# Global attention on one core: the causal pass runs its scores eight steps further behind q and k, the shared PSUM bank is used once per step, and the rotary pass spreads its bursts over steps

## The chip, the cores and the metric

The kernel runs on one NeuronCore of a Trainium2 chip. The metric is the device time of one execution in microseconds (us). Before the change it is 7770.42 us, the median of three runs (7765.85 to 7779.87).

## The reference, cut to what matters

The input `x` has 16 sequences of 512 tokens with 128 channels. Six stages follow one another: a mixture of experts, causal attention, the mixture again, two layers of local attention with a feed-forward net, rotary attention, and two local layers again. The change touches the two global attentions, stages two and five. Both have 16 heads of 8 channels.

```python
# causal: scores clipped to [-100, 100], maximum taken, 1e-8 added to every probability
attn = where(causal, q @ k.T * HD**-0.5, -inf);  a = clip(attn, -100, 100)
e = exp(a - max(a));  p = e / (sum(e) + 1e-6) + 1e-8
x = x + ((p / sum(p)) @ v) @ w_proj.T
# rotary: q and k turned by position, plain softmax
x = x + (softmax(q @ k.T * HD**-0.5) @ v) @ w_proj + b_proj
```

Each attention sees `layernorm(x)` in the causal stage; the rotary stage's layer norm comes without scale and shift from the same helper.

## The kernel before

All 16 sequences stay in SBUF in `X`. One class, `GlobalAttention`, writes both stages, one sequence at a time in a modulo pipeline: a sequence is laid out over steps, and each `body` call of each engine walks 32 steps (`SLOTS`) and does, in every step, what is due then for the sequence before, the present one and the next. Numbers such as `Q = -28` or `O = 44` in the table at lines 1377 to 1389 say at which step of a sequence's own count something is due; taken modulo 32 they say with what it coincides in a running pipeline. All five engines keep their own order written out by hand, and semaphores (`Signal`) alone tie them. An engine works in order: one that waits holds up all that is behind it.

One sequence goes through these parts.

- Norm. VectorE copies `xs`, does four `bn_stats`, seven small operations on the moments (`vector_stats`), GpSimd raises to the power of -0.5 (`Norm.pool`, line 123), and VectorE applies the norm (`vector_apply`).
- q, k, v. TensorE transposes and multiplies in one PSUM bank `m`; ScalarE or VectorE empties it. Every q and k is split into three bf16 parts (`move_part` on ScalarE, `subtract_part` on GpSimd), which SyncE writes to HBM and reads back spread over 72 partitions (`spread`).
- a: first scores. `a_scores` computes scores with queries on partitions into three banks, two tiles per step; VectorE's `top` takes the negated maximum of each. Per four heads (a group, 8 steps) GpSimd splits the maxima into parts (`top_parts`), TensorE transposes them through bank `m` (`transpose_tops`, line 1897), ScalarE copies them out (`take_mT`) and sends them by DMA into rows of q (`spread_top`).
- b: second scores. `b_scores` computes them again with keys on partitions and the maximum subtracted, in three further banks, two tiles per step. Causal: VectorE's `clip` bounds them with `floor` (16 floors per sequence, each a matmul into bank `m` that ScalarE's `take_floor` copies out), and ScalarE takes the exponential. Rotary: ScalarE takes it from PSUM.
- Output. `times_v` sums into bank `o`, `take_o` copies, `transpose_o` brings four blocks of 128 queries into bank `m`. Causal: ScalarE copies a block (`move_o_rows`) and GpSimd's `output` works out the denominator and scales, twelve small operations per block with a power of -1 at line 1512. Rotary: VectorE does it with a reciprocal (line 1624). `transpose_on`, `project` and `result` end the sequence.

Bank `m` thus has 31 uses in a causal sequence of 32 steps: 16 floors, 4 transposed maxima, 4 outputs, and one each for the normed input, q, k, v, the sums of v, the transposed output and the projection. TensorE may use it again only after its reader on another engine is done. Before the change the transposed maxima fall in the same step as a group's last floor (steps 2, 10, 18 and 26), and the first scores of the next sequence begin at step 17 (`A = -15`), seven steps after the third part of k is due (`PARTS[1] + 2 = -22`).

Of the kernel before, what the change touches and what calls it, by code (L numbers as in the profile page):

```python
# [16 lines left out]
ALU = mybir.AluOpType  # L17
# [35 lines left out]
class Norm:  # L53
# [30 lines left out]
    def vector_stats(self, v, g, src):  # L84
        g = g - self.behind
        for b in range(NB):
            v.bn_stats(self.stats[:, b, :], src[:, b, :]).then_inc(self.stats_ready.sem, 1)  # L87

        me, mo = self.stats[:, :, 1], self.stats[:, :, 4]
# [1160 lines left out]
class GlobalAttention:  # L1250
# [10 lines left out]
    def __init__(self, ctx, nc, kind, before=None):  # L1261
# [36 lines left out]
        self.out_step = sig("out_step", NB * 11 - 2 if self.causal else NB)  # L1298
# [6 lines left out]
        if self.causal:  # L1305
# [8 lines left out]
            self.away_ready = sig("away_ready", 1)  # L1314
            self.tables_made = ctx.enter_context(nc.semaphore(kind + "_tables_made"))
# [4 lines left out]
    def emit(self, nc, run, X, W):  # L1320
# [3 lines left out]
        with ExitStack() as ctx:  # L1324
# [23 lines left out]
            den = sb("den", [P, 3, HEADS])  # L1348
# [40 lines left out]
            FLOOR, V_SUM, AWAY = -1, 29, 33  # L1389
# [36 lines left out]
            def _(pl):  # L1426
# [57 lines left out]
                def output(g, b):  # L1484
# [5 lines left out]
                    n0 = 11 * b  # L1490
# [5 lines left out]
                    pl.wait_ge(self.onT_ps.sem, self.onT_ps.at(g, 0))  # L1496
                    pl.wait_ge(self.on_ready.sem, self.on_ready.at(g, b))

# [12 lines left out]
                    pl.wait_ge(self.out_step.sem, self.out_step.at(g, n0 + 6))  # L1511
                    pl.tensor_tensor(d2, d2, number("minus_1"), ALU.pow).then_inc(self.out_step.sem, 1)
                    pl.tensor_tensor(u, vsum[:, 0, :, :], bc(d1), ALU.mult).then_inc(self.out_step.sem, 1)
                    pl.wait_ge(self.out_step.sem, self.out_step.at(g, n0 + 8))
                    if b < NB - 1:
                        pl.tensor_tensor(w, vsum[:, b + 1, :, :], bc(away[:, b, :]), ALU.mult)\
                            .then_inc(self.out_step.sem, 1)
                        pl.wait_ge(self.out_step.sem, self.out_step.at(g, n0 + 9))
                        pl.tensor_tensor(u, u, w, ALU.add).then_inc(self.out_step.sem, 1)
                        pl.wait_ge(self.out_step.sem, self.out_step.at(g, n0 + 10))  # L1520
                        n0 += 2
                    pl.tensor_tensor(w, o, u, ALU.add).then_inc(self.out_step.sem, 1)
                    pl.wait_ge(self.out_step.sem, self.out_step.at(g, n0 + 9))
                    pl.tensor_tensor(on[:, b, :, :], w, bc(d2), ALU.mult).then_inc(self.on_ready.sem, 1)

                def body(g, par, there):
                    for s in range(SLOTS):
                        for d, _ in in_slot(s, STATS):
                            if d in there:
                                n.pool(pl, g + d, W["minus_half"])  # L1530
                        for d, gr in in_slot(s, TOP_PARTS, GROUPS, STEPS):
                            if d in there:
                                top_parts(g + d, later(d, par), gr)
                        for x in range(2):
# [23 lines left out]
            def _(v):  # L1558
                for s in fresh(*n.of_vector, self.xs_ready, self.top,
                               *((self.tops_clipped, self.clipped, self.moved) if causal else  # L1560
# [6 lines left out]
                def stats(g):  # L1567
# [4 lines left out]
                    n.vector_stats(v, g, xs)  # L1572
# [56 lines left out]

                def result(g):  # L1630
# [11 lines left out]
                def body(g, par, there):  # L1642
                    for s in range(SLOTS):
                        if causal and 0 in there:
                            clip(g, s)
# [4 lines left out]
                        for b in range(NB):  # L1650
                            for d, _ in in_slot(s, O[b]):
                                if d in there and not causal:
                                    output(g + d, b)
# [640 lines left out]
```

## Time and profile before

| | before |
|---|---|
| median of three runs | 7770.42 us (7765.85 to 7779.87) |
| the profiled execution's own time | 7780.45 us |
| its span, first to last instruction | 7778.4 us |
| mean granted TensorE clock | 0.910 |
| busy: PE, DVE, ACT, POOL | 6449.0, 5193.6, 3732.1, 3194.1 us |

PE is TensorE (PEld its weight loads), DVE VectorE, ACT ScalarE, POOL GpSimd, SP SyncE. The clock is a share of full speed: 1.00 is 2.4 GHz and 0.50 is 1.2 GHz, and a value between is a mean over a stretch that has both. A stage is found in the trace by the first and last instruction on its tiles: causal from about 766 to 2160 us, rotary from about 4720 to 5920 us. A period is the time from the copy `xs` of one sequence to that of the next.

### The profile page before, as it was taken

To read this page: it belongs to the slowest core of one execution; us is meant where nothing else is said; L and a number is where in the kernel's file an instruction comes from. 1 tells how busy PE (TensorE), PEld (TensorE's weight loads), DVE (VectorE), ACT (ScalarE), POOL (GpSimd) and SP (SyncE) were. 2 spreads that over 40 slices of the span, in tenths; PEclk is the share of its full clock that TensorE was granted. 3 is DMA by queue.
4 is the path that set the end of the run, shared out by engine and by line. 5 is a ranking of instruction groups with operands and counts; after the bars stand their busy time and mean duration, and the time that the engine had idled before them with its cause. 6 is when DMAs were issued, how large, how long until landed. Compare 5 with 4: busy or idle time off the path is not lost. (4 is left out here: it accounts for less than half of the span.)

```text
span 7778.4 us, 129509 instructions
## 1 busy us (share of the span) xinstructions
PE 6449.0 (83%) x43200; PEld 3719.6 (48%) x43200; DVE 5193.6 (67%) x11773; ACT 3732.1 (48%) x9544; POOL 3194.1 (41%) x3308
## 2 busy tenths in 40 slices
PE   7997678788789978887888885999996888878887
PEld 4554344444345545555456652233332555546654
DVE  4555677777645557776577755777765777567775
ACT  2222456555522225555266632666664555446662
POOL 0001244434400007776188832221123777348870
PEclk9999677777789999999999997998888999999999
DMA  1000212112000000000011112221220000101111
GB/s 37 1 1 4 54 37 54 37 39 52 19 15 1 1 24 21 22 20 22 21 24 24 23 25 49 54 48 43 54 54 32 22 22 21 24 20 23 24 23 43
DMA packets 166592, 220.02 MB, mean 28 GB/s; under 512 B 83055, under 2 KB 127802, under 8 KB 160698
## 3 DMA queue, kind: packets, MB, share of 16 engines
q1 hardware_dynamic: 164026, 210.17, 11.4%
q8 instruction: 365, 5.98, 0.3%
q14 instruction: 281, 2.30, 0.1%
q10 hardware_dynamic: 1920, 1.57, 0.1%
HBM read 96.87 MB, written 37.75 MB: 17 GB/s over the span
## 5 line engine op out<-in xcount | busy, mean ns | idle before, releaser
L1037 ACT ACTIVATE loc_probs_s<-loc_s,loc_tops 128x128 f32<-128x128 f32 x2048 | 735.6, 369 | 582.7 <-DVE loc_tops L928 577.4
L801 POOL TENSOR_TENSOR loc_rn<-loc_ss,common_minus_half 128x16 f32<-128x16 f32 x256 | 747.8, 2921 | 242.3 <-DVE loc_ss L882 242.3
L1598 DVE TENSOR_REDUCE rotary_tops<-rotary_a 128x1 f32<-128x512 f32 x1024 | 655.0, 685 | 270.1 <-PE rotary_a L1888 269.2
L1598 DVE TENSOR_REDUCE causal_tops<-causal_a 128x1 f32<-128x128 f32 (+3 forms) x1024 | 469.4, 487 | 345.0 <-PE causal_a L1891 342.9
L821 POOL TENSOR_TENSOR loc_probs_s<-loc_probs_s,loc_rs 128x512 f32<-128x512 f32 x512 | 533.1, 1041 | 317.8 <-DVE loc_rs L932 317.8
L1751 ACT ACTIVATE rotary_pT<-rotary_b 128x512 f32<-128x512 f32 x1024 | 546.4, 603 | 207.0 <-PE rotary_b L1918 206.4
L320 ACT ACTIVATE moe_sg<-moe_g 128x512 f32<-128x512 f32 x448 | 267.6, 597 | 753.1 <-PE moe_u L366 752.7
L260 DVE TENSOR_TENSOR moe_h<-moe_sg,moe_u 128x512 f32<-128x512 f32 x448 | 304.9, 686 | 432.7 <-ACT moe_sg L320 432.7
L123 POOL TENSOR_TENSOR moe_norm_rstd<-moe_norm_veps,common_minus_half 128x4 f32<-128x4 f32 x32 | 32.3, 1009 | 1300.0 <-DVE moe_norm_veps L106 1300.0
L1156 PE MATMUL loc_s<-loc_kT,loc_qT 128*64 128x256 f32 x4096 | 548.5, 391 | 0.0
L364 PE MATMUL moe_g<-moe_hTs,stage_wup 128*128 128x512 f32 (+1 forms) x896 | 485.0, 623 | 38.1 <-DVE moe_h L260 37.9
L1111 PE MATMUL loc_qk<-stage_wqkv,loc_hTs 128*128 128x512 f32 x1024 | 500.6, 613 | 18.0 <-DVE loc_t L901 14.6
L1747 ACT ACTIVATE causal_pT<-causal_pT 128x512 f32<-128x512 f32 (+3 forms) x1024 | 417.0, 462 | 166.6 <-DVE causal_pT L1614 151.5
L893 DVE TENSOR_TENSOR loc_t<-loc_qk,stage_turn_cos_scaled 128x1024 f32<-128x1024 f32 x256 | 313.5, 1225 | 262.6 <-POOL loc_qk_turned L795 231.4
L1918 PE MATMUL causal_b<-causal_q_rows,causal_k_rows 75*128 75x512 bf16 (+3 forms) x1024 | 368.3, 360 | 128.9 <-DVE causal_pT L1614 128.5
L1918 PE MATMUL rotary_b<-rotary_q_rows,rotary_k_rows 75*128 75x512 bf16 x1024 | 422.1, 414 | 48.7 <-ACT rotary_pT L1751 46.7
L1614 DVE SCALAR_TENSOR_TENSOR causal_pT<-causal_b,causal_floor 128x512 f32<-128x512 f32 (+3 forms) x1024 | 450.3, 482 | 16.8 <-PE causal_b L1921 13.7
L1888 PE MATMUL rotary_a<-rotary_k_rows,rotary_q_rows 72*128 72x512 bf16 x1024 | 428.9, 420 | 38.6 <-issue 20.2
L366 PE MATMUL moe_u<-moe_hTs,stage_wup 128*128 128x512 f32 (+1 forms) x896 | 459.5, 594 | 0.0
L1037 ACT ACTIVATION_READ_ACCUMULATOR loc_probs_s<-loc_s,loc_tops 128x1 f32 x2048 | 423.0, 207 | 0.0
L1888 PE MATMUL causal_a<-causal_k_rows,causal_q_rows 72*128 72x128 bf16 (+3 forms) x1024 | 354.8, 348 | 77.2 <-DMA causal_k_rows<-causal_k_held 52.9
L928 DVE TENSOR_REDUCE loc_tops<-loc_s 128x4 f32<-128x512 f32 x512 | 350.0, 684 | 85.7 <-PE loc_s L1156 84.7
(263 smaller groups left out, 15865.7 us busy)
## 6 DMA issues: line engine op xcount, KB each, us to landing
loc_v_early<-loc_vs SPq DMA_DIRECT2D x448, 128.0 KB, 2.3
causal_q_rows<-causal_q_held SPq DMA_DIRECT2D x48, 384.0 KB
causal_k_rows<-causal_k_held SPq DMA_DIRECT2D x48, 384.0 KB
rotary_q_rows<-rotary_q_held SPq DMA_DIRECT2D x48, 384.0 KB
rotary_k_rows<-rotary_k_held SPq DMA_DIRECT2D x48, 384.0 KB
causal_k_held<-causal_parts SPq DMA_DIRECT2D x80, 128.0 KB, 2.9
rotary_k_held<-rotary_parts SPq DMA_DIRECT2D x80, 128.0 KB, 3.8
ffn_shifted<-stage_Y SPq DMA_DIRECT2D x64, 128.0 KB
```

The costliest lines, as they stand in the source:

```text
L364: pe.matmul(gate_bank[u % 2][0:m, :], W["wup"][:, col:col + m], hT[:, par, :], start=True, stop=True)
L366: pe.matmul(up_bank[u % 2][0:m, :], W["wup"][:, col + m:col + 2 * m], hT[:, par, :], start=True, stop=True).then_inc(self.up.sem, 1)
L801: pl.tensor_tensor(rn[:, t, :], ss[:, :], W["minus_half"][:, 0:2 * LH], ALU.pow)\
L821: pl.tensor_tensor(p_, p_, rs[:, k, :].unsqueeze(2).broadcast_to([P, UH, BAND]), ALU.mult)\
L1037: act.activation(probs[:, k % 4, j, :], s_bank[k % 2][:, j * BAND:(j + 1) * BAND], ACT.Exp, bias=top[:, k, j:j + 1], accum_out=sums[:, k, ...
L1111: ins = pe.matmul(qk_bank[:, part], hT[:, par, t * P:(t + 1) * P], wqkv[:, part], start=True, stop=True)
L1156: ins = pe.matmul(by_unit_head(bank)[rows[w], 2 * i:2 * i + 2, :], qT[:, t % 2, a, rows[w]], kT[:, a, :, c:c + BAND], start=False, stop=(i ...
L1598: v.tensor_reduce(tops[:, par, b, h:h + 1], a_bank[a % 3][:, 0:keys], AX.X, ALU.max, negate=True).then_inc(self.top.sem, 1)
L1614: v.scalar_tensor_tensor(out=pT[:, c, j, i, q0:SEQ], in0=b_bank[(2 * s + i) % 3][:, q0:SEQ], scalar=0.0, in1=floor[:, j, q0:SEQ], op0=ALU. ...
L1751: act.activation(p_, b_bank[(2 * s + i) % 3][:, :], ACT.Exp).then_inc(self.probs.sem, 1)
L1888: ins = pe.matmul(bank[:, 0:keys], rep["q"][0:PAIR_ROWS, par, h, b * P:(b + 1) * P], rep["k"][0:PAIR_ROWS, par, h, 0:keys], start=True, st ...
L1918: ins = pe.matmul(b_bank[x % 3][:, q0:SEQ], rep["k"][0:ROWS, par, h, kb * P:(kb + 1) * P], rep["q"][0:ROWS, par, h, q0:SEQ], start=True, s ...
```

## The change

In the causal pass everything from the first scores on is due later relative to q and k: `A` from -15 to -8 while q, k and their parts are due one step later; the second scores, exponentials, `times_v` and floors eight steps later; the outputs one step later, so that their distance to `times_v` shrinks. The transposed maxima get a step of their own (3, 11, 19, 27), three steps after `top_parts`. In a running pipeline the steps modulo 32 are then: maxima 3, 11, 19, 27; normed input 4, q 5, k 6; floors 7 to 10, 15 to 18, 23 to 26 and 31 to 2; v 12; outputs 13, 14, 20, 21; transposed output 28; projection 29; sums of v 30. The waits on bank `m` are rewritten for this order.

GpSimd's power of -1 leaves `output`. VectorE takes a reciprocal instead (`inverse`, one step after the block's transposition), into a double buffer, with a new semaphore: VectorE waits for GpSimd's sixth operation of the block, and GpSimd waits for VectorE before its last.

In both passes the norm's statistics are cut in two (`STATS` two blocks, the next step two blocks and the moments), and `apply` follows one step later in causal, two in rotary. In the rotary pass the normed input, q and k come one step later, k's parts three and v four steps later; GpSimd does `top_parts` ahead of the norm's power.

```diff
-            for b in range(NB):
-                v.bn_stats(...)                    # in vector_stats, all four at once
+    def vector_blocks(self, v, src, blocks):
+        for b in blocks:
+            v.bn_stats(self.stats[:, b, :], src[:, b, :]).then_inc(self.stats_ready.sem, 1)
+    def vector_moments(self, v, g):
...
             if causal:
-                STATS, APPLY, H_T, Q, K, V = -32, -31, -29, -28, -27, -21
-                PARTS = -27, -24
-                O, ON_T, PROJECT = (44, 45, 51, 52), 59, 60
+                STATS, APPLY, H_T, Q, K, V = -32, -30, -28, -27, -26, -20
+                PARTS = -26, -23
+                O, ON_T, PROJECT = (45, 46, 52, 53), 60, 61
             else:
-                STATS, APPLY, H_T, Q, QS, K, KS, V = -32, -31, -29, -28, -27, -26, -25, -21
-                PARTS = -26, -23
+                STATS, APPLY, H_T, Q, QS, K, KS, V = -32, -29, -28, -27, -26, -25, -24, -17
+                PARTS = -25, -20
-            lag = 0 if causal else 8
-            A, TOP_PARTS, TOP_T, MOVE_TOP = -15 + lag, -7 + lag, -6 + lag, -6 if causal else -5 + lag
-            B, EXP, TIMES_V, MOVE_O = -1 + lag, lag, 5 + lag, 11 + lag
-            FLOOR, V_SUM, AWAY = -1, 29, 33
+            MOMENTS = STATS + 1
+            A, B, EXP, TIMES_V, FLOOR = -8 if causal else -7, 7, 8, 13, 7
+            TOP_PARTS, TOP_T, MOVE_TOP, MOVE_O = (0, 3, 3, 20) if causal else (1, 2, 3, 19)
+            V_SUM, AWAY = 30, 41
...
                 def output(g, b):                  # GpSimd, causal
+                    pl.wait_ge(self.inverse.sem, self.inverse.at(g, b))
...
-                    pl.tensor_tensor(d2, d2, number("minus_1"), ALU.pow).then_inc(self.out_step.sem, 1)
...
-                    pl.tensor_tensor(on[:, b, :, :], w, bc(d2), ALU.mult).then_inc(self.on_ready.sem, 1)
+                    pl.wait_ge(self.inverse.sem, self.inverse.at(g, b + 1))
+                    pl.wait_ge(self.onT_ps.sem, self.onT_ps.at(g, 0))
+                    pl.tensor_tensor(on[:, b, :, :], w, bc(den[:, 3 + b % 2, :]), ALU.mult)...
...
+                def inverse(g, b):                 # VectorE, at step O[b] + 1
+                    v.wait_ge(self.out_step.sem, self.out_step.at(g, 10 * b + 6))
+                    v.wait_ge(self.inverse.sem, self.inverse.at(g, b))
+                    v.reciprocal(den[:, 3 + b % 2, :], den[:, 2, :]).then_inc(self.inverse.sem, 1)
...
                 def transpose_h(g, par):
-                    pe.wait_ge(self.mT_ready.sem, self.mT_ready.at(g, (2 if causal else 1) - GROUPS))
+                    pe.wait_ge(self.mT_ready.sem, self.mT_ready.at(g, 1 - GROUPS))
...
                                     # floors, first of a group: what has to have left bank m
+                                    if j == 0:
+                                        pe.wait_ge(self.mT_ready.sem, self.mT_ready.at(i, gr + 1))
+                                    if j == 0 and gr == 0 and 1 in there:
+                                        pe.wait_ge(self.qk_ready.sem, self.qk_ready.at(i + 1, 2))
...
+                                    elif j == 0 and gr == 3:
+                                        pe.wait_ge(self.vsum_ready.sem, self.vsum_ready.at(i, 1))
```

## Rows read from the trace of the kernel before

**Rows 1.** Busy time by stage: stretch, length, engines' busy us (instructions), clock, DMA.
```profile
766.00:2160.00 1394.00, 1057.71 (x7488) 592.89 (x7488) 962.14 (x2386) 771.64 (x1681) 593.77 (x1188) 0.76 0.18 42
...
4720.00:5920.00 1200.00, 1023.77 (x5145) 342.63 (x5144) 809.53 (x1495) 689.44 (x1298) 253.84 (x452) 0.87 0.21 48
```
**Rows 2.** The copy `xs`: count, min/median/max ns, first and last start.
```profile
L1569 DVE TENSOR_SCALAR causal_xs<-X x16: 405/420/421, 767.8 to 1974.5; 128x512 f32<-128x512 f32 x16
L1569 DVE TENSOR_SCALAR rotary_xs<-X x16: 417/418/13709, 4736.9 to 5779.7; 128x512 f32<-128x512 f32 x16
```
**Rows 3.** Busy time as in rows 1, one causal period in the running pipeline.
```profile
1403.09:1485.04 81.95, 66.00 (x468) 37.43 (x468) 59.46 (x150) 48.11 (x106) 35.88 (x74) 0.77 0.18 43
```
**Rows 4.** Waits in that causal period: who <- for whom: us, times, longest.
```profile
DVE causal_tops L1598 <- PE causal_a L1891: 21.0, 32, 3.0
...
PE causal_b L1918 <- DVE causal_pT L1614: 8.3, 9, 3.0
...
PE causal_m L1897 <- POOL causal_topp L1468: 4.7, 2, 2.5
...
PE causal_a L1888 <- DMA causal_k_rows<-causal_k_held: 2.9, 1, 2.9
```
**Rows 5.** Timeline, GpSimd, two output blocks of that stage: start, us, instruction [idle before].
```profile
1435.32 0.22 POOL L1499 TENSOR_TENSOR causal_den<-causal_away,stage_numbers 128x16 f32<-128x16 f32 x1 [7.38 <-ACT causal_o_rows L1688]
...
1437.13 2.91 POOL L1512 TENSOR_TENSOR causal_den<-causal_den,stage_numbers 128x16 f32<-128x16 f32 x1
...
1442.04 0.41 POOL L1524 TENSOR_TENSOR causal_on<-causal_ot,causal_den 128x128 f32<-128x128 f32 x1
```
**Rows 6.** Timeline, VectorE, the same stretch.
```profile
1434.87 1.02 DVE L1598 TENSOR_REDUCE causal_tops<-causal_a 128x1 f32<-128x384 f32 x2
...
1437.18 1.02 DVE L1598 TENSOR_REDUCE causal_tops<-causal_a 128x1 f32<-128x384 f32 x2 [0.76 <-PE causal_a L1891]
...
1440.28 1.15 DVE L1614 SCALAR_TENSOR_TENSOR causal_pT<-causal_b,causal_floor 128x512 f32<-128x512 f32 x2
1441.34 1.28 DVE L1598 TENSOR_REDUCE causal_tops<-causal_a 128x1 f32<-128x512 f32 x2
...
1445.02 0.29 DVE L1598 TENSOR_REDUCE causal_tops<-causal_a 128x1 f32<-128x128 f32 x1 [1.09 <-PE causal_a L1891]
```
**Rows 7.** Rotary's reciprocal on VectorE, all stage: columns as in rows 2.
```profile
L1624 DVE RECIPROCAL rotary_den<-rotary_m x64: 248/257/259, 4921.9 to 5911.9; 128x16 f32<-128x16 f32 x64
```
**Rows 8.** Causal's clip of the maxima on VectorE, all stage.
```profile
L1604 DVE TENSOR_SCALAR causal_tops<-causal_tops x64: 167/175/1176, 828.5 to 2083.4; 128x16 f32<-128x16 f32 x64
```
**Rows 9.** Causal's floors, by line: xcount | busy, mean ns | idle before.
```profile
L1845 PE MATMUL causal_m<-causal_q_rows,causal_ones_rows 75*128 75x512 bf16 x256 | 110.5, 432 | 0.3 <-ACT causal_floor L1737 0.3
```
**Rows 10.** Busy time as in rows 1, three rotary periods one after another.
```profile
5217.73:5291.36 73.63, 67.56 (x321) 22.09 (x320) 49.25 (x95) 43.62 (x82) 13.91 (x28) 0.84 0.21 48
5291.36:5363.24 71.88, 65.80 (x321) 21.53 (x320) 49.11 (x94) 43.62 (x82) 13.91 (x28) 0.86 0.21 49
5363.24:5425.97 62.73, 56.66 (x321) 19.96 (x320) 48.21 (x94) 42.28 (x82) 13.91 (x28) 1.00 0.24 56
```
**Rows 11.** Waits of TensorE in the second of these rotary periods.
```profile
PE rotary_b L1918 <- ACT rotary_pT L1751: 2.8, 4, 1.2
...
PE rotary_m L1897 <- POOL rotary_topp L1468: 1.5, 1, 1.5
...
PE rotary_a L1888 <- DVE rotary_tops L1598: 1.0, 1, 1.0
...
PE rotary_m L1845 <- ACT rotary_mT L1688: 0.6, 1, 0.6
```
**Rows 12.** Timeline, ScalarE, rotary, a step with five tasks beside the exponentials.
```profile
5315.17 0.57 ACT L1688 ACTIVATE rotary_mT<-rotary_m 12x512 bf16<-12x512 bf16 x1
...
5317.12 0.59 ACT L1688 ACTIVATE rotary_vs<-rotary_m 128x512 f32<-128x512 f32 x1
...
5318.12 2.06 ACT L1751 ACTIVATE rotary_pT<-rotary_b 128x512 f32<-128x512 f32 x4
```

More of the change, by code:

```diff
@@ L1296, in __init__ @@
         self.o_ps = sig("o_in_psum", NB)
-        self.out_step = sig("out_step", NB * 11 - 2 if self.causal else NB)
+        self.out_step = sig("out_step", NB * 10 - 2 if self.causal else NB)
         self.on_ready = sig("on_ready", NB)
@@ L1314, in __init__ @@
             self.away_ready = sig("away_ready", 1)
+            self.inverse = sig("inverse", NB)
             self.tables_made = ctx.enter_context(nc.semaphore(kind + "_tables_made"))
@@ L1347, in emit @@
             oT = sb("oT", [P, 2, GROUPS, SEQ])
-            den = sb("den", [P, 3, HEADS])
+            den = sb("den", [P, 5, HEADS])
             on = sb("on", [P, NB, HEADS, HD])
@@ L1533, in body @@
                                 top_parts(g + d, later(d, par), gr)
+                        for d, _ in in_slot(s, MOMENTS):
+                            if d in there:
+                                n.pool(pl, g + d, W["minus_half"])
                         for x in range(2):
@@ L1559, in _ @@
                 for s in fresh(*n.of_vector, self.xs_ready, self.top,
-                               *((self.tops_clipped, self.clipped, self.moved) if causal else
+                               *((self.tops_clipped, self.clipped, self.moved, self.inverse) if causal else
                                  (self.turn, self.biased, self.out_step, self.on_ready))):
@@ L1571, in stats, with rest_of_stats @@
                     v.wait_ge(self.xs_ready.sem, self.xs_ready.at(g, 1))
-                    n.vector_stats(v, g, xs)
+                    n.vector_blocks(v, xs, range(0, NB // 2))
+                def rest_of_stats(g):
+                    n.vector_blocks(v, xs, range(NB // 2, NB))
+                    n.vector_moments(v, g)
                 def turn(g, x, swapped):
@@ L1643, in body @@
                     for s in range(SLOTS):
-                        if causal and 0 in there:
-                            clip(g, s)
+                        for d, k in in_slot(s, EXP, SLOTS):
+                            if d in there and causal:
+                                clip(g + d, k)
                         for d, m in in_slot(s, A, GROUPS * ATOPS // 2):
@@ L1650, in body @@
                         for b in range(NB):
-                            for d, _ in in_slot(s, O[b]):
+                            for d, _ in in_slot(s, O[b] + 1 if causal else O[b]):
                                 if d in there and not causal:
                                     output(g + d, b)
+                                elif d in there:
+                                    inverse(g + d, b)
                         for d, _ in in_slot(s, PROJECT):
@@ L1667, in body @@
                                 stats(g + d)
+                        for d, _ in in_slot(s, MOMENTS):
+                            if d in there:
+                                rest_of_stats(g + d)
                         for d, _ in in_slot(s, APPLY):
@@ L2026, in body @@
                                 pe.wait_ge(result_read.sem, result_read.at(g + d, 0))
-                                pe.wait_ge(self.floor.sem, self.floor.at(g + d, HEADS))
-                                if 1 in there:
-                                    pe.wait_ge(self.mT_ready.sem, self.mT_ready.at(g + 1, 1))
+                                pe.wait_ge(self.mT_ready.sem, self.mT_ready.at(g + d, GROUPS))
                                 sum_v(g + d, later(d, par))
@@ L2033, in body @@
                                 if causal and 0 in there:
-                                    pe.wait_ge(self.floor.sem, self.floor.at(g, HEADS))
-                                    if 1 in there:
-                                        pe.wait_ge(self.mT_ready.sem, self.mT_ready.at(g + 1, 1))
+                                    pe.wait_ge(self.mT_ready.sem, self.mT_ready.at(g, GROUPS))
                                 transpose_on(g + d)
```

47 lines of the change are left out of this document (18 added, 29 removed).

## Prediction

> **What bounds the kernel now.** I read five views in this order: busy time by stage, to see how long the two touched stages are; the copies of `xs`, which mark where a sequence begins; single periods; the waits in them; and the timelines around the longest waits.
>
> The two stages take 1394 and 1200 us of the span, and both run TensorE at a mean clock below full speed, 0.76 and 0.87 [rows 1]. Nothing else is touched. From first to last copy there are 15 intervals: causal (1974.5 - 767.8) / 15 = 80.4 us on average, rotary 69.5, or 68.6 without the first copy's extra 13.3 us [rows 2].
>
> A running causal period is 81.95 us, with TensorE busy for 66.0, VectorE for 59.5, ScalarE for 48.1 and GpSimd for 35.9 [rows 3]. No engine is full: the 16 us in which TensorE idles are three waits, and the reader should see that they add up: 8.3 for VectorE (clips), 4.7 for GpSimd's split maxima, 2.9 for the DMA of k's rows, 15.9 together [rows 4]. A clock of 0.77 between the levels 0.5 and 1.0 means 46% of the period at 1.2 GHz, some 38 us.
>
> Rotary is cleaner. Three periods follow one another with 73.63, 71.88 and 62.73 us; in each TensorE idles for 6.1 us (length less busy time), and the whole difference lies in its busy time, 67.6 and 65.8 at clock 0.84 and 0.86 against 56.7 at 1.00 [rows 10]. So a slow phase costs 9.1 to 10.9 us, and two of these three have one. In the second of them the waits are 2.8 for the exponentials (longest 1.2), 1.5 for the split maxima, 1.0 for VectorE, 0.6 for the maxima's copy [rows 11]. The 1.2 and the 0.6 come from one crowded step: ScalarE copies the maxima, issues their DMA, copies o, v and a part of k before it returns to the exponentials 2.95 us later [rows 12]; the slow phase of that period begins right behind it.
>
> **Part by part, rotary.** v moves from step 11 to 15 and k's parts from 9 to 11 to 12 to 14, so ScalarE's crowded step loses two copies: from 5317.12 to 5318.12, 1.0 us [rows 12]. TensorE's wait of 0.6 for the maxima's copy goes with v, since v is made four steps behind it. Splitting the statistics and putting `top_parts` ahead of the norm's power acts on the 1.5 and the 1.0, which follow VectorE's burst. Together 3.1 us of idle time are addressed [rows 11]; I take half, 1.2 to 1.6, because the maxima's copy, its DMA and o still share a step. The DMAs of k leave three steps later, about 6.5 us, and the first scores follow 11 steps behind, so SyncE's queue has slack; the queue holds nothing else in this stage. No instruction is added but semaphore waits.
>
> What matters is the slow phase. I expect it to vanish, as the crowded step ahead of it shrinks; the period is then the third one's 62.73 less about 1.2, or 61.5. Bounds: 59.6 (62.73 - 3.1) and 66.4 (69.5 - 3.1, slow phases stay). Against 68.6 that is 7.1 us, times 15 intervals: **107 us**.
>
> **Part by part, causal**, per period of 81.95 us:
> The split maxima: GpSimd's block runs from 1435.32 to 1442.45, and 2.91 us of that is the power, which goes [rows 5]. Two blocks then take 2 x 4.2 = 8.4 us in place of 14.3, and the transposition waits three steps behind `top_parts`. The wait of 4.7 goes (VectorE idles up to 3.0 each time [rows 4], so 4.7 to 6.0); I take -4.7.
> k's rows: 13 steps of lead in place of 7, one step being 81.95 / 32 = 2.6 us, cover the wait of 2.9. But VectorE was behind there and idled for only 1.1 before the next maximum [rows 6]: -1.1 (bounds -1.1 to -2.9).
> The reciprocal: four per period at 0.257 us [rows 7], +1.0. Its wait has no row. VectorE must wait in order for GpSimd's sixth operation, and all clips and maxima queue behind it, so TensorE runs out of banks. From the rows: the first block's sixth operation ends at about 1437.1, 1.8 us after the block starts [rows 5]; VectorE would ask at 1435.89, when the maxima of the next step are done, and sat idle for 0.76 before the following ones anyway [rows 6]: 0.5. The second block begins when the first is through, at 1442.6 - 2.9 = 1439.7, and its sixth operation ends at 1441.5; VectorE would ask at 1438.20 [rows 6]: 3.3. Two pairs make 7.6, the upper bound; nothing where VectorE arrives late is the lower. In the new order the maxima of those steps are the 1.28 kind rather than 1.02 [rows 6], and the second pair comes after steps in which VectorE is the late one. I take +4.0.
> The statistics: the longest wait for a clip is 3.0 [rows 4], at this burst; cut over three steps it should halve: -1.5 (0 to -3.0).
> The phase of a and b: before, the widest clips and the widest maxima share a step, 1.15 + 1.28 = 2.43 us of VectorE [rows 6]; shifted by seven against eight, the widest clips meet maxima narrower than the 1.02 kind, at least 0.26 less in each of four groups, 1.0: -1.5 (0 to -2.5).
> Bank `m`: the first floor now follows k, the second output and the sums of v by one step, so TensorE waits for ScalarE's copy. The nearest row is rotary's 0.6 [rows 11], three times 0 to 0.6: +1.0.
> The clock: 38 slow us. Rotary prices 20 slow us (28% of 71.88) at 9.1, or 0.45 per us, where TensorE sets the pace [rows 10]; here VectorE shares it. Fewer long stalls should take a third of them at half that price: -3.0 (0 to -17).
> Clip of the maxima: the median is 0.175 and the longest 1.176 us [rows 8]; moved by one step it may meet GpSimd's long subtractions more or less often: 0 (±1.0). The Trainium skill, SBUF — State Buffer, section "Who interferes with whom", says that a VectorE `tensor_scalar` in SBUF and a GpSimd instruction lock each other out of a shared port for a whole instruction; the 1.176 agrees. By that rule spreading VectorE's `tensor_scalar` work beside a busier GpSimd costs the upper 1.0 per period, 13 us in all.
>
> Sum: 81.95 - 4.7 - 1.1 + 1.0 + 4.0 - 1.5 - 1.5 + 1.0 - 3.0 = 76.15, a gain of 5.8. The 15 intervals hold about 13 running periods (13 x 81.95 = 1065 of 1206.7 us, the rest is two lighter ones): 75 us. Behind the last sequence nothing covers its four blocks: 4 x 2.9 = 12. Some 5 for the half-filled periods at the end: **92 us**. The fill stays: the steps that have only first or only second scores are 15 each afterwards, as many as before within one.
>
> Total 199. The profiled execution took 7780.45 us, so 7581; it lies 10 us above the median of 7770.42, so 7571, rounded to 7570.
>
> **Rivals.** *A, the wait only changes its engine.* GpSimd's blocks still run one after the other, and TensorE stands still behind VectorE's wait as it did behind the maxima. For it: the 3.3 us above. Against it: VectorE is often late. With 7.6 in place of 4.0 and no change of the clock the period is 82.75, causal loses 10 and keeps the 12 + 5: 7770 - 107 - 7 = 7656.
> *B, rotary's slow phases stay.* The step that has the maxima's copy, its DMA and o still stops TensorE. Then only the 3.1 us of idle time go, 46 in place of 107: 7631. For it: the third period has the same 6.1 us of idle time as the others and yet runs at 1.00, so the stalls alone don't decide [rows 10]. The Trainium skill, TensorE: Matmul & The Clock Gate, section "A second HAM failure mode: psum-queue depth-cycling", says that small idle gaps between groups of matmuls, if they come often, make the clock swing between its two levels. By that rule the phases stay and the time is this rival's; the traces bear it out in so far as the crowded step's gaps are 1.2 and 0.6.
> *C, the bank chain, slower.* With a use of `m` in 31 of 32 steps each must be emptied by ScalarE, in order behind its exponentials, within one step. At rotary's 0.6 for each [rows 11] that is 18.6 us in place of 1.0: a period of 93.75, 13 x 11.8 = 153 lost, less 17 and 107: 7799. It decides from (13 x 5.8 + 17 + 107) / 13 = 15.3 more per period, about 0.5 us per use. Against it: floors already follow one another in four consecutive steps, and TensorE waited 0.3 us for them in the whole stage [rows 9].
> *D, causal follows rotary.* With the clock at half of its bound, -8.5, and the reciprocal's wait at 2, a period is 68.7; causal gains 189, 7474.
> *E, nothing comes of it*: the first scores still wait, 7770.
>
> **How the numbers follow.** Forecast 0.55 (its own range 7510 to 7620), A 0.15, B 0.13, D 0.10, C 0.05, E 0.02. Within 0.2%, 16 us, a measurement of this kernel cannot tell a change from none. Faster 0.93, same 0.02, slower 0.05. The range takes in A and B and reaches D: 7460 to 7680.
>
> **What would show it.** After: no wait of `transpose_tops` for GpSimd and none of the first scores for k's DMA in causal; `inverse` with idle time for GpSimd's sixth operation, about 1 us per reciprocal on average; causal periods of 73 to 79 us. In rotary a clock of 0.97 or more and equal periods near 61.5. I am wrong if rotary's clock stays below 0.92, if `inverse` holds VectorE for more than 7 us per period, or if floors wait for ScalarE by 0.5 us each.

## The result, and the profile after

| | before | after |
|---|---|---|
| median beside each other on one chip | 7774.10 us (4 runs) | 7636.91 us (7627.46 to 7640.80, 4 runs) |
| profiled execution: time, span | 7780.45, 7778.4 us | 7640.19, 7638.1 us |
| mean granted clock | 0.910 | 0.924 |

The ratio is 0.9823, 95% interval 0.9807 to 0.9838: 137 us less, where 200 were forecast (7570) and 7460 to 7680 was the range. The first view is that of the copies `xs` (count, shortest, median and longest in ns, first and last start) and of the last step of a causal sequence, as in [rows 2]:

```profile
L1576 DVE TENSOR_SCALAR causal_xs<-X x16: 404/418/420, 768.0 to 1910.4; 128x512 f32<-128x512 f32 x16
L1576 DVE TENSOR_SCALAR rotary_xs<-X x16: 414/418/13708, 4671.8 to 5639.6; 128x512 f32<-128x512 f32 x16
L1652 DVE TENSOR_TENSOR X<-causal_m,X x16: 691/692/692, 961.1 to 2086.2; 128x512 f32<-128x512 f32 x16
```

Rotary's 15 intervals took 1042.8 us and now take 967.8: -75. Causal's took 1206.6 and take 1142.4: -64, and from the last copy to the last result 175.8 in place of 179.5 (before, that result came at 2153.9). Together that is 143 us; the spans differ by 140, so the rest of the kernel lost 3 and the whole gain lies here.

Inside causal the gain has three places. The first two intervals, with the pipeline half filled, fell from 71.5 and 72.6 to 60.3 and 61.5 us, 22 together; the other 13 fell by 42, 3.2 each; the end by 4. The first is partly a shift: with the first scores later, the two intervals hold 423 of TensorE's matmuls in place of 526, and the end holds the rest. One running period and its waits, against [rows 3, 4] (who, for whom: us, times, longest):

```profile
1360.80:1439.32 78.52, 67.39 (x471) 36.33 (x469) 58.81 (x155) 47.79 (x106) 24.37 (x70) 0.78 0.19 45
```
```profile
DVE causal_tops L1609 <- PE causal_a L1913: 13.2, 26, 1.8
...
PE causal_b L1940 <- DVE causal_pT L1625: 7.9, 7, 2.7
...
DVE causal_den L1644 <- POOL causal_den L1516: 5.3, 4, 1.9
...
PE causal_o L1958 <- ACT causal_oT L1710: 1.1, 2, 0.6
...
PE causal_m L1867 <- issue: 0.8, 1, 0.8
...
PE causal_m L1867 <- ACT causal_floor L1759: 0.5, 1, 0.5
...
PE causal_m L1867 <- ACT causal_mT L1710: 0.4, 1, 0.4
```

TensorE's waits for the split maxima (4.7) and for k's rows (2.9) are gone. In their place VectorE waits 5.3 us for GpSimd at the new reciprocal. TensorE idles 11.1 us (78.52 - 67.39) in place of 15.9, and still 7.9 of that for clips; 1.1 for the copy of bank `o` and 0.8 (in the period ahead of this one put down to the DMA of the maxima's rows) are new. The clock has hardly risen, 0.77 to 0.78, and TensorE's busy time is 67.4 where it was 66.0: of the 4.8 us less idle time the period keeps 3.4.

The timeline shows what that 5.3 does. VectorE around the second reciprocal of a period, then TensorE in the same microseconds, then busy time and clock of stretches around the two pairs of reciprocals (columns as in [rows 1]):

```profile
1395.39 1.29 DVE L1609 TENSOR_REDUCE causal_tops<-causal_a 128x1 f32<-128x512 f32 x2 [0.54 <-PE causal_a L1913]
1398.48 0.25 DVE L1644 RECIPROCAL causal_den<-causal_den 128x16 f32<-128x16 f32 x1 [1.81 <-POOL causal_den L1516]
1398.65 0.19 DVE L1615 TENSOR_SCALAR causal_tops<-causal_tops 128x16 f32<-128x16 f32 x1
1398.76 1.14 DVE L1625 SCALAR_TENSOR_TENSOR causal_pT<-causal_b,causal_floor 128x512 f32<-128x512 f32 x2
```
```profile
1396.63 0.22 PE L1913 MATMUL causal_a<-causal_diag,ident 128*128 128x128 bf16 x1
1399.58 0.32 PE L1940 MATMUL causal_b<-causal_q_rows,causal_k_rows 75*128 75x384 bf16 x1 [2.73 <-DVE causal_pT L1625]
```
```profile
1390.20:1400.20 10.00, 6.43 (x54) 3.32 (x47) 5.31 (x15) 4.95 (x13) 6.25 (x21) 1.00 0.68 167
1400.40:1410.40 10.00, 9.85 (x61) 5.47 (x60) 7.72 (x19) 5.70 (x13) 1.58 (x7) 0.50 0.11 23
1411.00:1417.00 6.00, 4.43 (x35) 1.92 (x35) 2.89 (x9) 1.75 (x6) 4.72 (x17) 1.00 0.00 0
1417.50:1430.50 13.00, 12.51 (x72) 7.10 (x73) 10.30 (x26) 9.09 (x20) 1.37 (x6) 0.50 0.00 2
```

VectorE stands 1.81 us at the reciprocal, the clips queue behind it, TensorE waits 2.73 us for them, and right after that it runs at 1.2 GHz for some 10 us. The fourth reciprocal repeats it (1.87 on VectorE, 1.38 on TensorE, then 13 us at 0.50). Two of the period's three slow phases stand directly behind the wait that the change added. That is where they stand, and not yet why: in the two periods from 968.26 us on no wait for a clip is longer than 1.5 us, the second phase begins 36 us into the period behind a wait of 2.0 or 1.6 us for the DMA of the maxima's rows, and the slow time per period is 34.1 us all the same.

In rotary, three periods and the waits of the first, against [rows 10, 11]:

```profile
5132.27:5194.77 62.50, 57.46 (x321) 19.82 (x320) 48.02 (x94) 42.09 (x82) 13.93 (x28) 1.00 0.24 56
5194.77:5259.11 64.34, 58.96 (x321) 20.11 (x320) 48.03 (x94) 42.09 (x82) 13.91 (x28) 0.97 0.24 55
5259.11:5323.66 64.55, 59.14 (x321) 19.99 (x320) 48.02 (x94) 42.08 (x82) 13.92 (x28) 0.97 0.23 55
```
```profile
PE rotary_b L1940 <- ACT rotary_pT L1773: 2.9, 6, 0.6
PE rotary_m L1919 <- POOL rotary_topp L1474: 1.0, 1, 1.0
PE rotary_b L1940 <- DMA rotary_q_rows<-rotary_mT: 0.9, 1, 0.9
```

No period of 72 or 74 us is left. But the undisturbed one is 62.50 where it was 62.73: nearly the whole gain is the slow phase, and a wait of 0.9 for the DMA of the maxima's rows is new.

### The profile page after: what moved, and what is told of

It is laid out like the page before. It is cut to its first block and busy times, and to the rows that moved or that the text cites. A ratio compares the mean times of both kernels' runs of the same rounds, so it can differ in the third digit from the quotient of the medians.

```text
span 7638.1 us, 129637 instructions
## 1 busy us (share of the span) xinstructions
PE 6411.8 (84%) x43200; PEld 3688.1 (48%) x43200; DVE 5174.2 (68%) x11837; ACT 3713.9 (49%) x9544; POOL 3008.6 (39%) x3244
## 5 line engine op out<-in xcount | busy, mean ns | idle before, releaser
L1940 PE MATMUL rotary_b<-rotary_q_rows,rotary_k_rows 75*128 75x512 bf16 x1024 | 392.4, 385 | 61.7 <-ACT rotary_pT L1773 47.6
L1910 PE MATMUL rotary_a<-rotary_k_rows,rotary_q_rows 72*128 72x512 bf16 x1024 | 400.2, 392 | 23.4 <-issue 20.7
L800 POOL TENSOR_TENSOR loc_qk_turned<-loc_t 128x512 f32<-128x512 f32 x256 | 398.7, 1557 | 0.0
```

The source lines that it names most:

```text
L1940: ins = pe.matmul(b_bank[x % 3][:, q0:SEQ], rep["k"][0:ROWS, par, h, kb * P:(kb + 1) * P], rep["q"][0:ROWS, par, h, q0:SEQ], start=True, s ...
```

## The experiments

The columns copies are first to last copy of `xs`, 15 intervals, from each profile. A ratio is against the kernel before on the same chip.

| kernel | ratio, 95% interval | causal copies | rotary copies |
|---|---|---|---|
| before | 1 | 1206.6 | 1042.8 |
| after | 0.9823 (0.9807 to 0.9838) | 1142.4 | 967.8 |
| rotary alone | 0.9899 (0.9882 to 0.9915) | 1209.5 | 965.9 |
| causal alone | 0.9919 (0.9904 to 0.9934) | 1147.3 | 1047.6 |
| v and parts of k back | 0.9960 (0.9945 to 0.9975) | 1140.4 | 1071.1 |
| statistics whole | 0.9869 (0.9855 to 0.9884) | 1141.9 | 1001.7 |
| v back | 0.9801 (0.9774 to 0.9828) | 1147.4 | 952.8 |
| parts of k back | 0.9906 (0.9884 to 0.9929) | 1141.5 | 1030.3 |
| odd reciprocals later | 0.9717 (0.9695 to 0.9740) | 1069.8 | 966.7 |
| all reciprocals later | 0.9726 (0.9702 to 0.9750) | 1095.0 | 967.2 |
| power on GpSimd | 0.9832 (0.9806 to 0.9857) | 1143.3 | 961.2 |
| last parts of k late (causal) | 0.9810 (0.9788 to 0.9832) | 1141.7 | 964.5 |
| odd later, v back | 0.9691 (0.9668 to 0.9715) | 1074.5 | 955.1 |
| the same, one block first | 0.9697 (0.9674 to 0.9719) | 1070.4 | 956.7 |

**Each stage alone.** The kernel before with rotary's table, split statistics and GpSimd order only:

> Causal as before, only rotary's steps, its split statistics and the order of GpSimd's work changed. The two stages share no engine time across their border, so the parts should add: rotary's first copy of xs to its last result 1106 us as in the changed kernel (1179.5 before), causal's 1386 as before, and the kernel 74 us below before, about 7700 us. Rival: the gain of rotary rests in part on what causal hands over (its drain, the clock at the border): then rotary stays above 1125 us and the kernel above 7720.

The kernel after with rotary's old table, whole statistics and old order:

> Causal as in the changed kernel, rotary's steps, its whole burst of statistics and its order on GpSimd as before. If the parts add: causal 1318 us from first copy of xs to last result (1386 before), rotary 1180, kernel 67 us below before, about 7707 us. Rival as in the run with rotary alone: a sum of the two single gains that misses 137 us by more than 15.

The losses of 1.01% and 0.81% sum to 1.82%, against 1.77% for both: the stages add, and each can be studied by itself.

**What starts rotary's slow phases.** Four edits of the table:

```diff
-  STATS, APPLY, ..., V = -32, -29, ..., -17      PARTS = -25, -20
+  ...,               V = ..., -21                PARTS = -25, -23   # v and parts of k back
+  STATS, APPLY, H_T = -32, -31, -28              # statistics whole, MOMENTS = STATS, GpSimd's order of before
+  ...,               V = ..., -21                PARTS = -25, -20   # v back
+  ...,               V = ..., -17                PARTS = -25, -23   # parts of k back
```

> The changed kernel, with v back at step 11 and k's parts back at steps 7 and 9 of rotary, so that ScalarE's crowded step is as full as before; split statistics stay. Theory of the prediction (the crowded step starts the phases of 20 us at 1.2 GHz): they come back in two of three periods, rotary's mean period 68 to 70 us, kernel 70 us above the changed one, about 7707. Rival (VectorE's burst of statistics started them): periods stay at 62 to 64.5 us, kernel within 15 us of 7637.

> The changed kernel, with rotary's statistics in one burst again, the normalisation one step behind them and GpSimd's power ahead of the split maxima as before; v and k's parts stay at their later steps. Theory of the prediction (the crowded step decides): no phases of 20 us at 1.2 GHz, periods 62 to 65 us, kernel within 15 us of 7637. Rival (the burst started them): they come back, mean period 68 to 70 us, about 7707. If both this run and the one with the crowded step stay at 7637, either edit alone is enough; if both go to 7707, both are needed.

With v and k's parts both back, every period from the fifth on is 71.7 us, so the phases are back, in all periods rather than two of three. The kernel lies some 107 us above the changed one where 70 were expected. TensorE's waits in the 7.5 us before a phase (timeline), and the clock of the stretch before and behind:

```profile
5119.23 0.38 PE L1940 MATMUL rotary_b<-rotary_q_rows,rotary_k_rows 75*128 75x512 bf16 x1 [0.96 <-ACT rotary_pT L1773]
...
5121.85 0.38 PE L1940 MATMUL rotary_b<-rotary_q_rows,rotary_k_rows 75*128 75x512 bf16 x1 [0.32 <-ACT rotary_pT L1773]
5122.80 1.13 PE L1867 MATMUL rotary_m<-stage_rotary_wqkv,rotary_hTs 128*128 128x128 f32 x8 [0.57 <-ACT rotary_mT L1710]
...
5125.75 0.59 PE L1940 MATMUL rotary_b<-rotary_q_rows,rotary_k_rows 75*128 75x512 bf16 x1 [1.17 <-ACT rotary_pT L1773]
```
```profile
5115.00:5125.00 10.00, 7.73 (x45) 2.68 (x43) 5.86 (x10) 7.22 (x14) 5.78 (x9) 1.00 0.51 121
5125.75:5145.75 20.00, 20.00 (x64) 4.62 (x65) 8.73 (x13) 9.60 (x18) 1.11 (x5) 0.50 0.41 99
```

While the clock is low TensorE is busy without a break, 20.00 of 20.00 us: here the phase comes after the idle time, not with it. The Trainium skill, TensorE: Matmul & The Clock Gate, section "A second HAM failure mode: psum-queue depth-cycling", says that frequent short idle between groups of matmuls makes the clock go back and forth; the rows agree in so far as four short waits (0.32 to 1.17 us) stand ahead of the phase; why such waits are followed by a phase in one period and not in another no run here shows.

Whole statistics cost 34 us of copies (some 0.5% of the kernel): most periods are 64.0 to 64.6, four are 69.2 to 69.6 with a phase of 13.7 us. The waits of 0.99 for the maxima and 1.50 for the split maxima are back in both kinds: a period of 69.35 and the one behind it, 64.39 at clock 1.00, have the same. So these waits alone don't start a phase. The kernel comes out between the two theories' times. Both edits were needed, the crowded step being the dearer. This run undoes three things at once (the cut of the statistics, the step of the normalisation, GpSimd's order); which of them counts is not shown. Which part of the crowded step?

> The changed kernel, with only v back at step 11 of rotary, where ScalarE also copies the maxima and o and issues their DMA; k's parts stay at 12 to 14. With v and k's parts both back every period had four waits of TensorE in 7.7 us (0.96, 0.32, 0.57, 1.17) and a phase of 20 us at 1.2 GHz behind the last, period 71.7. Theory (the waits of 0.57 for the maxima's copy and of 1.17 for the exponentials behind it, both v's doing, start the phase): phases stay in most periods, period 70 to 72 us, kernel 85 to 115 above the changed one. Rival (the parts of k, for which ScalarE waits 1.02 for GpSimd ahead of the exponentials, start it): period 62 to 65.

> The changed kernel, with only k's parts back at steps 9 to 11 of rotary; v stays at 15. Theory (v's waits start the phase): no phases of 20 us, period 62 to 65 us, kernel within 20 us of the changed one. Rival (the parts start it): period 70 to 72 us, kernel 85 to 115 above the changed one.

The theory fell. With v back nothing returns but one phase of 13.7 us in 15 intervals; its plain period is even 61.1 (5003.26 to 5064.40, TensorE busy 57.25, clock 1.00), and its copies take 15 us less than after, as they do in the two later kernels with v at step 11 (955 and 957; the kernels with v at 15 that have neither of the other two edits have 961 to 968). By the kernels' ratios, 0.9801 and 0.9823, the two can't be told apart. The waits for the maxima's copy and for their DMA are both absent there. With the parts back every period from the fifth on is 68.3, with a phase of 10.2 us: less than the rival's 70 to 72, but there. ScalarE in that kernel shows how, with GpSimd's split maxima and the subtraction behind them, and TensorE's wait at the end of it:

```profile
5248.31 0.63 ACT L1710 ACTIVATE rotary_parts<-rotary_rest 128x512 bf16<-128x512 f32 x1 [1.02 <-POOL rotary_rest L1450]
5248.84 1.07 ACT L1773 ACTIVATE rotary_pT<-rotary_b 128x512 f32<-128x512 f32 x2
5249.80 0.57 ACT L1710 ACTIVATE rotary_mT<-rotary_m 12x512 bf16<-12x512 bf16 x1
5250.40 0.76 ACTq L1751 DMA_DIRECT2D rotary_q_rows<-rotary_mT  x1
5251.26 0.60 ACT L1710 ACTIVATE rotary_oT<-rotary_o 128x512 f32<-128x512 f32 x1 [0.89 <-ACT rotary_mT L1710]
5251.75 0.62 ACT L1710 ACTIVATE rotary_parts<-rotary_rest 128x512 bf16<-128x512 f32 x1
5252.27 2.05 ACT L1773 ACTIVATE rotary_pT<-rotary_b 128x512 f32<-128x512 f32 x4
```
```profile
5245.60 0.23 POOL L1474 TENSOR_TENSOR rotary_topp<-rotary_tops,stage_numbers 128x16 bf16<-128x16 f32 x1
...
5247.11 1.16 POOL L1450 TENSOR_TENSOR rotary_rest<-rotary_full,rotary_parts 128x512 f32<-128x512 f32 x1
```
```profile
5253.01 0.58 PE L1940 MATMUL rotary_b<-rotary_q_rows,rotary_k_rows 75*128 75x512 bf16 x1 [2.36 <-ACT rotary_pT L1773]
```

ScalarE stands 1.02 us for GpSimd's subtraction of k's rest, ahead of an exponential; all later tasks, the maxima's copy among them, slip by that. GpSimd is late because a group's split maxima, 1.5 us (5245.60 to 5247.11), run ahead of that subtraction. The same step with only v back also has three copies, but there ScalarE stands idle before each:

```profile
4963.55 0.59 ACT L1710 ACTIVATE rotary_mT<-rotary_m 12x512 bf16<-12x512 bf16 x1 [0.57 <-PE rotary_m L1919]
...
4965.02 0.60 ACT L1710 ACTIVATE rotary_oT<-rotary_o 128x512 f32<-128x512 f32 x1 [0.89 <-PE rotary_o L1958]
4966.27 0.60 ACT L1710 ACTIVATE rotary_vs<-rotary_m 128x512 f32<-128x512 f32 x1 [0.65 <-PE rotary_m L1867]
```

So the number of copies doesn't decide by itself, and k's parts do. That they do it by meeting a group's maxima on two engines is read from the timeline; no run moved the split maxima alone. Where the parts are back v's copy does cost something: 71.7 with it in that step, 68.3 without.

**The reciprocal's wait in causal.**

```diff
-  in_slot(s, O[b] + 1 if causal else O[b])
+  in_slot(s, O[b] + 1 + b % 2 if causal else O[b])     # odd ones later
+  in_slot(s, O[b] + 2 + b % 2 if causal else O[b])     # all later
```

> The changed kernel, with the reciprocals of blocks 1 and 3 one step (2.45 us) later, those of blocks 0 and 2 where they were. In a causal period of 78.52 us they held VectorE for 1.81 and 1.87 us; TensorE then waits 2.73 and 1.38 us for the clips behind them, and a phase at 1.2 GHz (10.5 and 13.5 us) begins right after each. Theory (the reciprocal's wait is the gain given back, clock included): VectorE's wait falls from 5.3 to about 1.6 us per period, TensorE's 4.1 us at those two places to below 1, the two phases go, period 66 to 73 us, kernel 75 to 160 us below the changed one. Rival 1 (the wait costs only its own length, the slow phases have another cause): period 75 to 76, kernel 35 to 45 below. Rival 2 (VectorE's wait is only slack): period 78.5, no change.

> The changed kernel, with all four reciprocals later, blocks 0 and 2 by one step and blocks 1 and 3 by two. Theory: no wait of VectorE for GpSimd is left (5.3 us per period before this edit), the two slow phases behind it go, period 65 to 72 us, not above that of the run with the odd ones alone. Rival 1: 73 to 75 us. Rival 2: 78.5. A further possibility: GpSimd's second block of a pair now starts later by the step that the first reciprocal moved, so the wait moves to the transposition of the outputs; then the period stays above that of the run with the odd ones alone.

Shown in part. With the odd ones later VectorE's wait falls to 2.0 us and the period to between 68.4 and 75.1, 72.9 on average over 13. Three periods of that kernel, and two stretches of the third:

```profile
963.23:1031.63 68.40, 56.84 (x471) 30.55 (x469) 57.12 (x155) 47.68 (x106) 24.35 (x70) 0.95 0.22 52
...
1326.62:1397.97 71.35, 61.08 (x471) 33.01 (x469) 57.91 (x154) 47.74 (x106) 24.36 (x70) 0.88 0.21 50
1397.97:1472.94 74.97, 65.99 (x471) 35.77 (x469) 58.64 (x154) 48.01 (x106) 24.36 (x70) 0.80 0.19 47
```
```profile
1434.57:1444.81 10.24, 9.75 (x59) 5.31 (x60) 8.22 (x22) 5.96 (x11) 4.14 (x15) 0.50 0.38 79
1455.05:1465.29 10.24, 10.24 (x63) 6.52 (x61) 7.35 (x18) 5.87 (x14) 0.00 (x0) 0.50 0.00 1
```

The instructions are the same; the clock steps from 0.95 to 0.88 to 0.80, and each step costs 3.0 to 3.6 us. So the 3.7 us of waiting removed (1.81 + 1.87) gave 3.5 in the worst period and 10 in the best. The part of the theory that failed is that the phases go with the waits: in the third period phases still begin 36.6 and 57.1 us in, close to the 39.5 and 56.6 of the changed kernel, and in the 8 us ahead of each TensorE has no wait above 0.84 us. The three periods have 6.8, 17.1 and 30.7 us at 1.2 GHz, the changed kernel's 34.1. An estimate from their lengths: at 34.1 the period would be 75.9, so about 2.6 us of the gain are the wait itself and the other 3.0 of the average are fewer slow us. With all four later no wait of VectorE for GpSimd is left in a running period, yet most periods are 75.1 at the same clock of 0.80: the last 2.0 us were slack, and the two ratios can't be told apart. Why the periods of one kernel have more or fewer phases stays open.

**The power itself.** The change's move of the inverse, undone:

```diff
+  pl.tensor_tensor(d2, d2, number("minus_1"), ALU.pow).then_inc(self.out_step.sem, 1)
-  v.reciprocal(den[:, 3 + b % 2, :], den[:, 2, :]).then_inc(self.inverse.sem, 1)
```

> The changed kernel, with the inverse of the denominators computed by GpSimd's power again (2.91 us each in the kernel before) and no reciprocal on VectorE. By the prediction's terms: VectorE loses 1.0 of work and its 5.3 us of waits (4.0 foreseen), and the transposition's waits for the split maxima return, 4.7 us per period; the two cancel, period 77 to 80 us, kernel within 30 us of the changed one. Rival 1 (two powers in a row make GpSimd later than before, as blocks now come at steps 13, 14, 20 and 21): waits for the split maxima above 6 us and period above 81. Rival 2 (the reciprocal's wait with its slow phases was the dearer of the two): period 70 to 75.

The first theory holds for the time: 77.7 to 79.4 us per running period. The period of that kernel with the longest wait, and that wait:

```profile
1361.79:1439.88 78.09, 61.85 (x471) 33.36 (x469) 57.15 (x151) 47.86 (x106) 36.02 (x74) 0.85 0.19 45
```
```profile
PE causal_m L1917 <- POOL causal_topp L1474: 6.4, 2, 5.7
```

Over 13 running periods the waits for the split maxima are 3.1 to 6.4, on average 4.0 (so rival 1's "above 6" is this one period); they stand where 5.3 and 1.0 of VectorE stood, and the ratios, 0.9832 and 0.9823, can't be told apart. As it was placed, the reciprocal paid nothing; with the odd ones one step later (0.9717) it is worth over 1%. The prediction's sum had these terms at -4.7 and +5.0.

**k's lead.** The second set of k's parts six steps later:

```diff
-  PARTS = -26, -23
+  PARTS = -26, -17
```

> The changed kernel, with the second set of k's parts six steps later in causal, so that its last DMAs again have about 7 steps of lead before the first scores. By the prediction's term the DMA's wait returns at up to 2.9 us per period and costs 1.1 of it: period 79 to 81.5, kernel 10 to 40 us above the changed one. Rival 1 (ScalarE's and GpSimd's parts at other steps decide, not the DMA): another wait than the DMA's grows. Rival 2 (one step is now shorter but 7 still suffice): no wait for k's DMA, 78.5.

Rival 2, with a touch of rival 1. No wait for k's DMA returned, though the lead is 7 steps again; waits for the DMA of the maxima's rows rose from 6.3 to 24.6 us (from 4 to 20 waits) over the running periods, and the mean period from 78.5 to 78.0 all the same. Before, 12 running periods held 41.3 us of waits for k's rows. The traces say why: seven steps of the table are not the same lead in time. The read of k's rows and the first scores that need them, before and in this run (SPq is SyncE's issue):

```profile
1434.00 1.12 SPq L1413 DMA_DIRECT2D causal_k_rows<-causal_k_held  x3
1444.61 0.27 PE L1888 MATMUL causal_a<-causal_k_rows,causal_q_rows 72*128 72x128 bf16 x1 [2.90 <-DMA causal_k_rows<-causal_k_held]
```
```profile
1411.34 1.12 SPq L1419 DMA_DIRECT2D causal_k_rows<-causal_k_held  x3
1423.89 0.22 PE L1910 MATMUL causal_a<-causal_k_rows,causal_q_rows 72*128 72x128 bf16 x1 [0.48 <-DVE causal_tops L1609]
```

Before, TensorE asked for the rows 4.9 to 7.7 us after the read was issued, and the wait ended 9.6 to 11.4 us after it (12 sequences). Here it comes to them after 10.7 to 13.9 us, when they lie ready, and in the changed kernel after 22.0 to 24.8. So this edit didn't bring the old lead back, and its result doesn't speak against lead as the cause. That the queue made k late is not borne out: k's transfers of 128 KB took 3.0 us from issue to landing before (median of one period), 4.2 in the changed kernel, where no wait is left, and 1.7 here, where q's stand further from them. (The first scores moved seven steps and k one, so they run six steps further behind k, 13 for 7; the title's eight is the shift of the second scores.)

**The best of both, and the statistics.**

> The changed kernel with two edits that each helped alone: causal's reciprocals of blocks 1 and 3 one step later, and rotary's v back at step 11. If the two stages add: causal periods 68 to 75 us, rotary periods 61 to 63, kernel 85 to 110 us below the changed one, about 7540 us beside a before of 7774. Rival: rotary with v back keeps falling into phases of 14 to 20 us (one of 15 intervals had 69.0), then its gain of about 15 us is not seen.

> As the run with both edits, and in causal only one of the four blocks of statistics beside the copy of xs, three one step later (two and two before). The first phase at 1.2 GHz of a causal period begins right after TensorE has waited 1.20 us for the clip behind the copy and the two blocks. Theory (the length of that wait starts the phase): wait about 1.0, phase gone in some periods, period 1 to 5 us shorter. Rival (VectorE's work only moves to the next step, whose clip is then late): TensorE's waits at the two steps sum to the same, period the same within 0.5 us.

The first edit pair adds: 7540.49 us, 3.1% below before and 1.3% below after by the ratios. Moving one more block of the statistics only cut TensorE's longest wait for a clip from 1.2 to 1.0, with 6.0 and 6.1 us in all: period 71.38 against 71.40. Over 13 running periods the averages are 72.9 and 73.2. The rival holds; between 1.0 and 1.2 us the length of that wait doesn't decide.

## Why the prediction was right, and where it was not

**Direction and rough size.** Right: both stages gain, but the sizes were too large by 67 us. The forecast's own range, 7510 to 7620, was missed by 17; the time lies in the stated range because that takes in the rivals. It lies nearer to rivals B (7631) and A (7656). With B that is chance: its mechanism is not what happened, since rotary's phases went. A's is half of the story: VectorE's wait, 5.3, lay between the 4.0 taken and A's 7.6, and the clock stayed.

**Rotary, 107 forecast, 75 measured.** Right that the slow phases vanish and that they are nearly all of the gain. Wrong in three ways. The 7.1 us per period were taken from all 15 intervals, but the first two, where the pipeline fills, have no phase of 20 us to lose and stay at 79 and 67 us (79.4 and 66.9 in place of 78.9 and 66.7): some 10 of the missing 32. The bare waits were to give 1.2 per period; they gave 0.2, because v at step 15 took back what k's parts gave: with v left at 11 the period is 61.1, close to the 61.5 forecast. And five periods kept short phases (64.0 to 64.6 at clock 0.97). The step that failed is "ScalarE's crowded step loses two copies": of the two moves v's is not needed (61.1 with v back) and that of k's parts is (68.3 with them back), by the timeline because GpSimd's lateness holds up ScalarE. That the move that counts was among those made is in part luck.

**Causal, 92 forecast, 68 measured**, term by term. Period: 76.15 forecast, 78.52 measured.
- Split maxima, -4.7: the wait went. Undoing the power alone brings back 4.0 on average, so the size holds as well.
- k's rows, -1.1: the wait of 2.9 went, and the trace bears out the reason given: the first scores come 24.2 us after the read's issue in place of 7.7. What it gave in time, between 1.1 and 2.9, no run shows.
- Reciprocals, +1.0 and +4.0: 1.0 (0.253 us each) and 5.3. The place was right, the second of each pair with 1.8 and 1.9 where 3.3 was the bound, the first with 0.9 and 0.8 where 0.5 stood.
- Statistics and phase of a and b, -3.0 together: not seen. TensorE's waits for clips went from 8.3 to 7.9, and 4.1 of these are those behind the reciprocals. With all reciprocals later, where VectorE no longer waits, 5.7 is left in most periods: some 2.6 of the 3.0 came, and the reciprocal took them back a second time, on TensorE. I had priced its wait on VectorE alone.
- Bank `m`, +1.0: 0.5 for floors and 0.4 for the maxima's copy. Near, so rival C was far off; the 1.1 for bank `o` was in no term.
- Clock, -3.0: a third of the 38 slow us, some 13, was to go; 3.4 went (37.5 to 34.1), and TensorE's busy time rose by 1.4. This is the mis-sized term: three phases stand in a period where four stood, and the waits taken away are not what decides on them.
- Clip of the maxima, 0 (±1.0): it came out 1.0 less on VectorE, the lower bound. Before, 14 of the stage's 64 clips took 1.17 us [rows 8], one in nearly every period, each beginning 7 to 17 ns behind a GpSimd subtraction of the parts and ending within 35 ns of its end; after the change one clip meets such a subtraction (0.864), and all 64 take 12.1 us in place of 25.7. What this is worth in time no run shows. One of the 14, with GpSimd's subtraction:

```profile
1423.27 1.16 POOL L1444 TENSOR_TENSOR causal_rest<-causal_full,causal_parts 128x512 f32<-128x512 f32 x1 [3.83 <-ACT causal_parts L1688]
1423.29 1.17 DVE L1604 TENSOR_SCALAR causal_tops<-causal_tops 128x16 f32<-128x16 f32 x1
```

The Trainium skill, SBUF — State Buffer, section "Who interferes with whom", describes a lock of the port that the two engines share, for a `tensor_scalar` that uses both of VectorE's ports; these rows agree with it. By that rule the prediction had up to 1.0 more; the change moved the clip away from the subtraction instead.

- Drain and half-filled periods, -17: -26, of which -22 in the first two intervals and -4 behind the last copy. "The fill stays" was wrong: work moved from the one end to the other. Undoing the power lengthens last copy to last result from 175.8 to 192.9 us (1910.9 to 2103.8), so the term of the drain is there too.

No run undoes the shift, the split statistics or the order on bank `m` of the causal pass by itself. How the 42 us of its running periods divide among them is read from the waits, and not shown.

## What to carry to other kernels

Moving a slow operation to a faster engine also moves the place where one waits; ask in the trace when its input is ready, and put it into the in-order queue a step behind that. A wait of 2 us on an engine that feeds TensorE can cost more than its length where slow phases stand behind it (5.6 us per period here for 3.7), but phases come without it too, so test by taking the wait away. And where a step is crowded, undo its parts one by one: the count of instructions pointed to v as much as to k's parts here, and only the parts, where two engines wait for each other, had to move. A lead counted in steps has to be checked in us, from the issue of the DMA to its first reader.

## What was not expected of the hardware

Phases at 0.50 came in a few lengths: some 3, 7, 10, 14, 17 and 20 us, with TensorE busy nearly throughout (20.00 of 20.00, 9.85 of 10.00 us). More idle time did not mean a lower clock: with the power on GpSimd the period with the wait of 5.7 us has clock 0.85, against 0.78 where the waits of 2.73 and 1.38 stand. So a kernel with less idle time can have the lower clock and the same period: 11.1 us idle and 78.52 against 16.2 idle (78.09 - 61.85) and 78.09. And within one kernel the same waits stood in periods with and without a phase (69.35 and 64.39 us in rotary with whole statistics).
